# A four-superblock pipeline in the last stage of a graph network kernel, with x held in SBUF

## The edit

The last stage gets unrolled loops of its own on each engine. In turn f, superblock f is summed and transposed, f - 1 goes through the first product and the softplus, f - 2 through the second product, and f - 3 is added to x. All of x is loaded by one transfer into `acc` at the end of the edge pass, updated in place and stored from there. The two softplus terms have two buffers, the four bias products of a superblock become one of 512 columns, from a row made once, and the products that nobody reads are left out. Removed lines of the old loops are cut below.

```diff
@@ -307,6 +307,9 @@
         node_st = sb("node_st", [P, QUAD])
         sums_at = 3 * GROUP * P + 8 * BANK + 2 * P
         sums = scratch[:, sums_at:sums_at + GROUP * P].rearrange("p (q b) -> p q b", q=4)
+        last_x = acc.rearrange("p (s j c) -> p s j c", j=4, c=P)
+        terms = [[flat(tab_s)[:, (2 * n + i) * SB:(2 * n + i + 1) * SB] for i in range(2)] for n in range(2)]
+        bout2_quad = hT_s[0:1, :]
         agg_in = scratch[:, 0:2 * COPIES * SB].rearrange("p (b k j c) -> p b k j c", b=2, k=COPIES, j=4)
         feat = scratch[0:n_feat, GROUP * P:2 * GROUP * P].rearrange("p (q e) -> p q e", q=4)
...
+                    def load_sums(f):
+
+                        if f >= 2:
+                            sp.wait_ge(aggT_mm, f + 1)
+                        for c in range(COPIES):
+                            sp.dma_start(agg_in[:, f % 2, c, :, :], agg_dram[c][0:nacc, :].rearrange(
+                                "(s j p) c -> p s j c", j=4, p=P)[:, f]).then_inc(agg_read[f % 2], 16)
+
+                    def store_last(f):
+
+                        sp.wait_ge(x_new, f + (turns(k, has_x) + 2))
+                        sp.dma_start(x_dram[p["xout"]][:, f], last_x[:, f]).then_inc(x_out, 16)
+
+                    for f in range(nsb + 5):
+                        if f < nsb:
+                            load_sums(f)
+                        if f >= 5:
+                            store_last(f - 5)
                 elif has_x(p) and k > 0:
                     if k == 5:
                         sp.wait_ge(s_x_out, units(reps) * 32 + 16)
                         settle(sp)
-                    if k == 6 and n_units:
-                        sp.wait_ge(s_x_out, units(reps) * 32 + reps * (16 * n_units) + 16)
...
+                    sp.wait_ge(x_out, 16 * turns(6, has_xout))
+                    sp.wait_ge(y_ready, turns(6, has_src))
+                    sp.wait_ge(s_x_out, units(reps) * 32 + reps * (16 * n_units) + 16)
+                    sp.wait_ge(s_y, so_far(reps, 5, has_src, reps * n_units) + 1)
+                    settle(sp)
+                    sp.dma_start(acc.rearrange("p (r c) -> p r c", c=P), x_dram[3].rearrange("p s j c -> p (s j) c")
+                                 ).then_inc(x_in, 16)
...
-
-                def body(f, l, b=0, uses=0):
+                    for f in range(nsb + 1):
+                        if f < nsb:
+                            act.wait_ge(aggT_mm, f + 3)
+                            act.wait_ge(out_mm, f + 1)
+                            act.activation(flat(h), ps[1][:], ACT.Copy).then_inc(y_copy, 1)
+                        if f >= 1:
+                            act.wait_ge(out_mm, f + 1)
+                            if f >= 3:
+                                act.wait_ge(y_sum, f - 1)
+                            a, b = terms[(f - 1) % 2]
+                            softplus_terms(ps[7][:], col["bout1"], a, b, out_parts, (f - 1) * 2 + reps * (2 * nq))
+                    continue
+
+                def body(f, l):
...
+                if p["src"] == "sum":
+                    for f in range(nsb + 2):
+                        if f < nsb:
+                            pe.wait_ge(agg_step, f * 3 + 3)
+                            pe.wait_ge(y_copy, f + 1)
+                            for j in range(4):
+                                mm = pe.matmul(ps[1][:, j * P:(j + 1) * P], agg_in[:, f % 2, 0, j, :], ident[:],
+                                               start=True, stop=True)
+                            mm.then_inc(aggT_mm, 1)
+                        if 1 <= f <= nsb:
+                            pe.wait_ge(y_copy, f + 1)
+                            pe.wait_ge(out_parts, f)
+                            pe.matmul(ps[7][:], W["wout1"][:], flat(h), start=True, stop=True).then_inc(out_mm, 1)
+                        if f >= 2:
+                            pe.wait_ge(x_new, f - 2 + (turns(k, has_x) + 1))
+                            pe.wait_ge(y_sum, f)
+                            pe.matmul(ps[0][:], ones[0:1, :], bout2_quad, start=True, stop=False)
+                            for j in range(4):
+                                mm = pe.matmul(ps[0][:, j * P:(j + 1) * P], yT[:, j * P:(j + 1) * P], W[p["upd"]][:],
+                                               start=False, stop=j == 3)
+                            mm.then_inc(upd_mm, 1)
+                    continue
+
...
@@ -1735,25 +1756,7 @@
                     for _ in range(times):
                         pe.matmul(ps[bank][:], ones_b[:], bfilt2_quad[:], start=True, stop=True)
 
-                def body(f, l, b=0, uses=0):
-                    if p["src"] == "sum":
-                        fill(5, 4)
-                        if f is not None:
-                            pe.wait_ge(agg_step, f * 3 + 3)
-                            pe.wait_ge(y_copy, f + 1)
-                            for j in range(4):
-                                mm = pe.matmul(ps[1][:, j * P:(j + 1) * P], agg_in[:, b, 0, j, :], ident[:],
-                                               start=True, stop=True)
-                            mm.then_inc(aggT_mm, 1)
-                        if l is not None:
-                            pe.wait_ge(y_sum, l + 2)
-                            update(l)
-                        if f is not None:
-                            fill(5, 3)
-                            pe.wait_ge(y_copy, f + 2)
-                            pe.wait_ge(out_parts, f + 1)
-                            pe.matmul(ps[7][:], W["wout1"][:], flat(h), start=True, stop=True).then_inc(out_mm, 1)
-                        return
+                def body(f, l):
                     if f is not None and has_upd(p):
                         fill(7, 6)
                         pe.wait_ge(y_ready, f + (turns(k, has_src) + 1))
...
-                def body(f, l, b=0, uses=0):
-                    if p["src"] == "sum":
-                        if f is not None:
-                            dve.wait_ge(agg_read[b], uses * 64 + 64)
+                if p["src"] == "sum":
+                    dve.wait_ge(c_mm, units_before(reps) + reps * n_units + 1)
+                    settle(dve)
+                    for j in range(4):
+                        step(dve.tensor_copy(bout2_quad[:, j * P:(j + 1) * P], bias_row["bout2"][:]))
+                    for f in range(nsb + 3):
+                        if f < nsb:
+                            dve.wait_ge(agg_read[f % 2], f // 2 * 64 + 64)
                             for n, (to, other) in enumerate(((0, 1), (2, 3), (0, 2))):
                                 if n == 2:
                                     dve.wait_ge(agg_step, f * 3 + 2)
-                                dve.tensor_tensor(agg_in[:, b, to], agg_in[:, b, to], agg_in[:, b, other], ALU.add
+                                dve.tensor_tensor(agg_in[:, f % 2, to], agg_in[:, f % 2, to], agg_in[:, f % 2, other], ALU.add
                                                   ).then_inc(agg_step, 1)
-                        if l is None:
-                            return
-                        dve.wait_ge(out_parts, l + 2)
-                        dve.tensor_tensor(yT[:], hT_s[:], tab_s[:, 0, 0:SB], ALU.add).then_inc(y_sum, 1)
-                        f = l
+                        if 2 <= f < nsb + 2:
+                            dve.wait_ge(out_parts, f)
+                            dve.wait_ge(upd_mm, f - 2 + turns(k, has_upd))
+                            dve.tensor_tensor(yT[:], *terms[f % 2], ALU.add).then_inc(y_sum, 1)
+                        if f >= 3:
+                            x_f = last_x[:, f - 3].rearrange("p j c -> p (j c)")
+                            dve.wait_ge(x_in, 16 * (turns(k, has_x) + 1))
+                            dve.wait_ge(upd_mm, f - 3 + (turns(k, has_upd) + 1))
+                            dve.tensor_tensor(x_f, ps[0][:], x_f, ALU.add).then_inc(x_new, 1)
+                    continue
+
+                def body(f, l):
                     if f is not None and has_x(p):
```

More of the change, by code:

```diff
@@ L790, in _ @@
                     tail(sp, reps, lambda f, t: flow_out(k, f, t))
+                elif p["src"] == "sum":
+                    def load_sums(f):
[12 more added lines that the diff above has]
+                            store_last(f - 5)
                 elif has_x(p) and k > 0:
@@ L794, in _ @@
                         settle(sp)
-                    if k == 6 and n_units:
-                        sp.wait_ge(s_x_out, units(reps) * 32 + reps * (16 * n_units) + 16)
-                        settle(sp)
                     sp.wait_ge(x_out, 16 * turns(k, has_xout))
[L800 to L806, removed]
                     def move_x(i):
@@ L815, in move_x @@
                                          ).then_inc(x_out, 16)
-                    if p["src"] == "sum":
[L819 to L833, removed]
+                    with sp.Fori(0, steps_of(p)) as i:
+                        move_x(i)
```

(7 more changed lines are left out.)

## The computation

```python
def _L3_gnn_ref(x, f_ij, rcut_ij, idx_i, idx_j, W_in2f, W_filt1, b_filt1, W_filt2, b_filt2, W_out1, b_out1, W_out2, b_out2):
    def ssp(v):
        return jax.nn.softplus(v) - jnp.log(2.0).astype(v.dtype)
    n_atoms = x.shape[0]
    h = x @ W_in2f
    Wij = ssp(f_ij @ W_filt1 + b_filt1) @ W_filt2 + b_filt2
    Wij = Wij * rcut_ij[:, None]
    x_ij = h[idx_j] * Wij
    agg = jax.ops.segment_sum(x_ij, idx_i, num_segments=n_atoms)
    out = ssp(agg @ W_out1 + b_out1) @ W_out2 + b_out2
    return out
...
    x = x + _L3_gnn_ref(h, edge_attr_20, edge_weight, src, dst, ...)
```

## Baseline

| what | value |
|---|---|
| time, median of 3 runs | 14565.15 us (14564.75 to 14573.57) |
| the profiled execution, time | 14570.56 us |
| the profiled execution, span | 14568.8 us |
| busy share of PE, DVE, ACT, POOL over the span | 57%, 50%, 26%, 73% |
| share of POOL in the chain that ended last | 47% |
| granted TensorE clock over the span | 0.642 |
| first loads of the last stage issued at | 14297.96 us |

### Its profile

How to read it: one execution, slowest core, us unless ns; L and a number is a source line. 1 busy time by engine, 2 the same in 40 slices (tenths; PEclk the granted TensorE clock), 3 DMA queues, 4 the chain that set the end, 5 groups by cost and what they waited for, 6 DMA issues and landing times.

```text
span 14568.8 us, 190448 instructions
## 1 busy us (share of the span) xinstructions
PE 8339.4 (57%) x36632; PEld 6717.0 (46%) x36633; DVE 7212.7 (50%) x27393; ACT 3806.2 (26%) x8759; POOL 10684.2 (73%) x10038
## 2 busy tenths in 40 slices
PE   2666666666664444444444444444445887888877
PEld 2555554555553333333333333333334666666654
DVE  6555555555554455554333334555555444444443
ACT  3555553222221000000000000000002555555552
POOL 2777776777775777776777777777776888888882
PEclk7666666777776555555555555555556777777777
DMA  4444443333335333332222223333334777777765
GB/s 132 115 114 116 117 116 92 92 99 99 99 99 149 87 92 92 92 92 72 55 55 56 55 55 78 103 103 103 104 104 98 125 124 125 124 125 124 124 120 127
DMA packets 1183974, 1477.22 MB, mean 101 GB/s; under 512 B 220849, under 2 KB 771016, under 8 KB 1183536
## 3 DMA queue, kind: packets, MB, share of 16 engines
q0 software_dynamic: 508272, 662.29, 23.9%
q1 hardware_dynamic: 562012, 653.76, 15.8%
q10 hardware_dynamic: 113364, 158.18, 3.8%
HBM read 1258.26 MB, written 220.99 MB: 102 GB/s over the span
## 4 chain that ended last, share of the span: by engine, by line
POOL 47%; issue 20%; DMA 11%; PE 2%; DVE 1%; POOLq 1%; ACTq 1%; ACT 1%; SPq 0%; DVEq 0%
POOL scratch L1027 21%; POOL rows L1027 21%; DMA agg_dram<-scratch,sum_row 11%; POOL agg_dram L1013 5%; PE ps L1730 0%; PE ps L1729 0%; ACTq L1178 0%; PE ps L1755 0%; POOLq L531 0%; DMA rows<-table_dram,row_st 0%; PE ps L1736 0%; PE ps L1577 0%; DMA scratch<-table_dram,row_st 0%; ACTq L1243 0%; PE ps L1532 0%
## 5 line engine op out<-in xcount | busy, mean ns | idle before, releaser
L1027 POOL DMA_INDIRECT rows<-table_dram,row_st x4160 | 4008.3, 964 | 1585.8 <-issue 1263.5
L1027 POOL DMA_INDIRECT scratch<-table_dram,row_st x4160 | 4002.2, 962 | 1286.0 <-issue 1256.9
L1013 POOL DMA_INDIRECT agg_dram<-scratch,sum_row x1664 | 2642.4, 1588 | 530.7 <-issue 379.5
L1577 PE MATMUL ps<-tab_s,rows 128*128 128x128 f32 x4992 | 1243.6, 429 | 1881.6 <-DMA rows<-table_dram,row_st 1783.0
L1577 PE MATMUL ps<-scratch 128*128 128x128 f32 x4992 | 1248.0, 430 | 1816.3 <-DMA scratch<-table_dram,row_st 1747.1
L1577 PEld LDWEIGHTS ps<-tab_s,rows 128*128 128x128 f32 x4992 | 1081.4, 320 | 2040.9 <-issue 1241.8
L1577 PEld LDWEIGHTS ps<-scratch 128*128 128x128 f32 x4992 | 1085.8, 321 | 2003.5 <-issue 1372.5
L2239 DVE TENSOR_TENSOR acc<-ps,acc 128x128 f32 x1248 | 364.5, 292 | 2958.6 <-PE ps L1577 2823.9
L2081 DVE SCALAR_TENSOR_TENSOR equal<-scratch,key_st,ones 128x224 bf16<-128x224 f32 (+1 forms) x3328 | 1312.9, 450 | 521.5 <-DMA scratch<-key_dram 257.2
L1590 PE MATMUL ps<-scratch,wrel 128*128 128x120 f32 x4240 | 1037.0, 399 | 52.7 <-DVE acc L2146 52.0
L2160 DVE TENSOR_TENSOR scratch<-ps,scratch 128x500 f32 x832 | 564.8, 679 | 988.2 <-PE ps L1615 803.4
(11 more groups left out here) (263 smaller groups left out, 13375.8 us busy)
## 6 DMA issues: line engine op xcount, KB each, us to landing
scratch<-in_src_row SPq DMA_DIRECT2D x832, 256.0 KB
scratch<-key_dram SPq DMA_DIRECT2D x416, 304.0 KB
scratch<-dst_dram ACTq DMA_DIRECT2D x416, 304.0 KB
scratch<-in_dst_row SPq DMA_DIRECT2D x416, 256.0 KB, 3.8
rows<-table_dram,row_st POOLq DMA_INDIRECT x4160
scratch<-table_dram,row_st POOLq DMA_INDIRECT x4160
scratch<-table_dram SPq DMA_DIRECT2D x416, 64.0 KB
agg_dram<-scratch,sum_row POOLq DMA_INDIRECT x1664
```

Of the source, the lines that this page charges most:

```text
L1013: pool.indirect_dma_start(agg_dram[j], bass.IndirectOffsetOnAxis(ap=sum_row[:, QUAD * q + j:QUAD * q + j + 1], axis=0), sums[:, q, j * P:( ...
L1027: pool.indirect_dma_start(row_banks[bank][:, u, :], None, table_dram[k], bass.IndirectOffsetOnAxis(ap=row_st[:, bank, u:u + 1], axis=0)).t ...
L1577: mm = pe.matmul(ps[bank][:, q * P:(q + 1) * P], rows[:, u, :], hot[:, u, :], start=u % QUAD == 0, stop=u % QUAD == QUAD - 1)
```

## On the chip

The kernel now needs 0.79% less time.

| | before | after |
|---|---|---|
| time, median of 4 runs each | 14569.36 us (14564.75 to 14575.34) | 14453.33 us (14451.2 to 14455.97) |
| span of the profiled execution | 14568.8 us | 14454.2 us |
| first addition of sums to the end of the span | 266.9 us | 145.6 us |
| one superblock (25 starts of the softplus sum, 24 gaps) | 10.30 us | 5.17 us |
| granted TensorE clock, stretches of 60 us from 14340 us on | 0.70 to 0.73 | 0.94 |

The ratio is 0.9921, with a 95% interval of 0.9908 to 0.9933: 116 us less. The stage itself is 121.3 us shorter, and it starts 6.7 us later.

What follows compares the result with a forecast made beforehand. The prediction took TensorE's in-order sequence as the last stage's bound, with other limits close below. It replaced 267 us by 25 x 6.0 = 150 us plus about 10 us of drain, 107 us less: 14460 us, range 14430 to 14505.

Steps and rivals of the forecast that it cites:

- TensorE's queue was the bound: Last stage: TensorE's in-order sequence sets the pace, busy 56.10 of 60 us, with the update waiting for its superblock's softplus.
- the unread products cost 3.0 us a superblock: Last stage, TensorE: the fillers cost 75.8 / 25 = 3.0 us per superblock, taken off as saved time.
- the clock would stay at 0.73 or fall: Last stage: TensorE falls from 9.35 to about 5.6 us at clock 0.73; at the low level, about 8.2 us a superblock.
- 6.0 us on a superblock: Last stage: pace taken for each of 25 superblocks, as no limit is alone and fillers no longer hold the clock.
- The one bias product of 512 columns: Last stage, TensorE: bias products cost 2.2 us per superblock; one 512-wide product comes back, estimated at 1.5 us.
- other limits lay close below: Last stage, per superblock: ScalarE 3.1 us, copy and softplus round through one bank about 5 us, loads with store 4.3 us.
- the x load costs nothing: Before 14298 us: the 6.55 MB x load moves into the flush of scatters, where DMA engines have room; counted as nothing.
- the drain takes 10 us: End of the last stage: about 10 us added after 25 x 6.0 = 150 us.
- The rival that unrolled code comes too slowly: Last stage: slow code fetch, low clock, 10 us a superblock, late x load, 14575 us; chance of slower 0.02.
- the clock stay at the low level throughout: Last stage: the uncertain term; at the low level throughout, about 8.2 us a superblock, 14515 us in all.

## Review

### Why the prediction was right, and which steps of it failed

The prediction was 14460 us, between 14430 and 14505; the kernel took 14453.33 us. The direction and the time were right, and the place: the last stage went from 266.9 to 145.6 us. Several terms of the sum were off and offset each other.

**The main cause.** The new order of the work, and fewer products on top of it. In the old order the second product of a superblock waits for that superblock's softplus with the first product of the next one behind it, in one queue. With the order alone undone in the changed kernel, a superblock took 8.95 us at a granted clock near 0.60, where the changed kernel takes 5.17 us at 0.94; the kernel was then 31 us faster than before, not 116. The new order with all the old products in it gained 61 us, the new products in the old order 33 us, and the whole change 116 us.

**That TensorE's queue was the bound: right.** It was busy 56.10 of 60 us before, and the wait for the softplus sat in its queue. It was not yet seen that much of that busy time was the low clock. With all old products in the new order, TensorE was busy for 60.00 of 60 us, and a superblock took 7.38 us at 0.91, where the old order took 10.30 us at 0.73. (The prediction read 10.0 us, with 9.35 of them busy, off one stretch; by the starts of the softplus sum over the stage it was 10.30 and 9.6 us.)

**That the unread products cost 3.0 us a superblock: wrong as a gain.** These are the seven products in each turn whose results nobody reads, and the prediction took them off as saved time. Left out alone, they made the kernel 15.5 us slower, and the clock was 0.50 for the whole stage. Together with the single bias product, and in the old order, the kernel gained 33 us. In the new order, going from the old products to the new ones shortens a superblock from 7.38 to 5.17 us. So the removal pays once the order is changed: there the clock is 0.89 to 0.91 with these products and 0.94 without them.

**That the clock would stay at 0.73 or fall: the step that failed.** The prediction took TensorE's work at the clock of before and put 6.0 us on a superblock, as the products that held the clock were to go. The clock rose to 0.94. Measured from the first additions to the last ones, a superblock took (14433.90 - 14308.61) / 24 = 5.22 us, 20 us less over the stage. The work was counted about right: TensorE was busy 53.44 / 60 x 5.17 = 4.6 us a superblock at 0.94, which at 0.73 would be 5.9 us, an estimate from these figures. (The one bias product of 512 columns took 29.9 / 25 = 1.2 us, for 1.5 forecast.) In the old order the unread products did hold the clock, as the prediction had it: 0.73 with them, 0.50 without. In the new order they are not needed for it.

With the order undone, TensorE had two waits of 1.0 to 1.3 us in a turn, and the groups behind the second ran at the low level (2.04 us for a bias product that takes 1.12 us in the changed kernel). The Trainium skill, in "TensorE: Matmul & The Clock Gate", Part 1, says it like this: "the default state is throttled, and activity releases the throttle." The Trainium skill's section "HAM oscillation — how this bites in real kernels" on that page describes a loop that drops to the low level in every turn because it waits for transfers. The run with the order undone agrees with both, with shorter waits. But waits do not order the clocks of all runs: with x loaded in pieces in the new order, TensorE waited for 16.9 of 110 us at a clock of 0.86 to 0.89, and in the kernel before for 16.2 of 180 us at 0.70 to 0.73. So it is shown that the order brings the higher clock; how it does so is not shown.

**That other limits lay close below: right.** The forecast had 4.3 us of transfers and about 5 us for a round of ScalarE. It is the transfers that took over. In the changed kernel the chain that ended last is made of loads, their issue, additions and transposes for 69.9%, and the DMA engines are at 0.91; the last operation of the softplus has 1.4% of the chain. With 256 KB more for each superblock (x loaded in pieces) it took 5.63 us at a DMA share of 0.96.

**That the x load costs nothing: off by a little.** It delayed the last scatters by 2.2 us (from 4.75 to 6.98 us behind those of before). The other 4.75 us of the later start were there before the load was issued.

**That the drain takes 10 us: mis-sized.** The 25 superblocks at 5.22 us are 130.5 of the 145.6 us, which leaves 15.1 us. The last update ran at the low level again (2.07 and 2.08 us), after a wait of 1.61 us for the addition of x.

In sum: 25 superblocks at 6.0 and 10 us of drain make 160 us, against the 145.6 us measured; the later start of 6.7 us takes back about half of the difference. That the total came out within 7 us is in part luck, as the superblocks were put too long, and the drain and the start too short. The rival that unrolled code comes too slowly, with 10 us a superblock, did not appear: the unrolled loops ran at 5.17 us. Nor did the clock stay at the low level throughout.

What the 3.8 us between the two orders (8.95 and 5.17 us) consist of can be told from TensorE's busy time. With the order undone it was busy for 142.49 of 180 us at 0.59 to 0.63, 7.1 us a superblock, and in the changed kernel for 4.6 us at 0.94: busy time times clock is 4.3 in both. So some 2.5 us are the same products at a lower clock, and 1.3 us are idle time. What stays open is how far the idle time brings the low clock. Holding the clock at 0.78 in the old order by four unread products gave 8.64 us, but there the single buffer of x became a new wait (80.5 us over 17 turns), so this run does not settle it.

### What to carry to other kernels

Before counting TensorE's busy time as work, read the granted clock of the stretch: at a low clock the busy share looks like a full engine (56.10 of 60 us at 0.73 here), and in another order a superblock with the same products took 7.38 us for 10.30. Put the consumer of a slow step (here the softplus) one turn later in the in-order queue, with a second buffer, before taking out products that fill the waits. Taken out first, they cost 15.5 us here.

### What was not expected of the hardware

- Less work made TensorE slower: without the seven unread products, in the old order, the granted clock was 0.50 throughout and the stage 16.5 us longer (14294.22 to 14577.6 us, for 14301.91 to 14568.8), though the engine showed 52.85 busy us of 60.
- A high busy share does not go with a high clock: 56.10 of 60 us at 0.73 in the old order, 53.44 of 60 us at 0.94 in the new one. Where TensorE never waited at all (the new order with the old products), it was 0.89 to 0.91: it fell in some turns, towards the end of the update, which alternates one-row bias products with the second product (a pair of second products took 0.49 us at 14400.68 and 0.80 us at 14401.55). The kernel before shows the same, 3 us behind the wait for the softplus (0.49 us at 14445.21, 0.80 us at 14446.24). Why there, no run here shows.
- The DMA engines moved 258 GB/s in the stage of the changed kernel (a share of 0.91) and 273 GB/s with x loaded in pieces (0.96), where they had 158 GB/s before.
